# Second graph pass: a bf16 table of edge counts instead of gathered h2 rows

**Trace summary.** How to read it: one execution, slowest core, us unless ns; L and a number is a source line. 1 busy time by engine, 2 the same in 40 slices (tenths; PEclk the granted TensorE clock), 3 DMA queues, 4 the chain that set the end, 5 groups by cost and what they waited for, 6 DMA issues and landing times. The chain is left out here.

```text
span 3772.2 us, 77714 instructions
## 1 busy us (share of the span) xinstructions
PE 3278.8 (87%) x18548; PEld 2787.5 (74%) x18548; DVE 2473.6 (66%) x6708; ACT 1579.6 (42%) x3670; POOL 2396.4 (64%) x2440
## 2 busy tenths in 40 slices
PE   5899999999999999985799976777777777729997
PEld 3799999999999999973588854555555555518886
DVE  6699998888888877777322245666666666652444
ACT  6566666666666666635688842000000000023232
POOL 1356777777777777667777776777777777740000
PEclk9999999999999999996899988999999999969999
DMA  5333333333333333301000013333333333300000
GB/s 148 85 84 83 84 84 84 85 84 85 85 85 84 84 86 85 83 10 28 2 1 1 1 32 88 105 105 105 105 105 105 105 105 106 106 19 16 17 19 29
DMA packets 331444, 265.16 MB, mean 70 GB/s; under 512 B 250311, under 2 KB 280068, under 8 KB 331259
## 3 DMA queue, kind: packets, MB, share of 16 engines
q0 software_dynamic: 100816, 207.58, 19.6%
q1 hardware_dynamic: 225172, 52.63, 7.0%
q10 hardware_dynamic: 5396, 4.32, 0.4%
HBM read 241.68 MB, written 21.99 MB: 70 GB/s over the span
## 5 line engine op out<-in xcount | busy, mean ns | idle before, releaser
L594 POOL DMA_INDIRECT W<-h,erec x1564 | 1518.7, 971 | 673.8 <-issue 396.6
L1082 PE MATMUL bank<-W 128*128 128x256 f32 x3128 | 779.7, 392 | 231.5 <-DMA W<-h,erec 228.9
L1082 PEld LDWEIGHTS bank<-W 128*128 128x128 f32 x3128 | 564.2, 190 | 447.0 <-issue 353.5
L949 PE MATMUL bank<-m_sb,W 128*128 128x256 f32 x3128 | 738.1, 379 | 0.0
L949 PEld LDWEIGHTS bank<-m_sb,W 128*128 128x128 f32 x3128 | 593.5, 190 | 76.9
L599 POOL DMA_INDIRECT rec_s<-R x506 | 522.7, 1033 | 154.2 <-issue 154.2
L1656 DVE SCALAR_TENSOR_TENSOR X<-bank,rs,X 128x256 f32 x782 | 342.3, 479 | 360.2 <-PE bank L1082 359.8
L690 ACT ACTIVATE st<-st (+5 forms) x13 | 2.9, 220 | 1087.7 <-DVEq L1218 1087.6
L743 ACT ACTIVATE W<-bank 128x512 f32<-128x512 f32 x391 | 233.5, 597 | 525.2 <-PE bank L949 522.5
L960 PEld LDWEIGHTS bank<-W 128*128 128x128 f32 x3128 | 410.4, 192 | 21.6 <-DVE W L1358 1.5
L936 PE MATMUL bank<-W,m1e 101*128 101x128 f32 x3128 | 415.0, 276 | 0.0
(11 more groups left out here) (299 smaller groups left out, 3923.1 us busy)
## 6 DMA issues: line engine op xcount, KB each, us to landing
W<-h,erec POOLq DMA_INDIRECT x1564
attr<-in_edge_attr SPq DMA_DIRECT2D x390, 50.0 KB, 1.8
h<-W SPq DMA_DIRECT2D x100, 128.0 KB, 1.7
rec_s<-R POOLq DMA_INDIRECT x506, 2.1
erec<-rec_d SPq DMA_DIRECT2D x391, 3.0 KB
erec<-rec_s SPq DMA_DIRECT2D x391, 3.0 KB, 1.8
out_x<-W SPq DMA_DIRECT2D x24, 256.0 KB, 2.1
rec_s<-srec,sidx POOLq DMA_INDIRECT x294, 2.2
```

Of the source, the lines that this page charges most:

```text
L594: eng.indirect_dma_start(out=Gt[:, a % GSET, g, :], out_offset=None, in_=table[:, :], in_offset=where).then_inc(s_out[a % GSET], 16)
L949: ins = eng.matmul(bank[4 + b][:, g * H:(g + 1) * H], S1[:, b, k, g * P:(g + 1) * P], m2_sb[:, k, :], start=False, stop=(k == 1 and g == G ...
L1082: ins = eng.matmul(bank[b][:, j * H:(j + 1) * H], hot, Gt[:, a % GSET, g, :], start=(g == 0), stop=(g == GRP - 1))
```

**Timings so far.**

| what | value |
|---|---|
| median of three runs | 3772.84 us |
| the profiled execution, its own time | 3773.85 us |
| span of its trace | 3772.2 us |
| busy PE / PEld / DVE / ACT / POOL | 3278.8 / 2787.5 / 2473.6 / 1579.6 / 2396.4 us |
| bytes moved, mean rate over the span | 265.16 MB, 70 GB/s |

**Task.**

```python
def _L1_gnn_ref(x, W, edge_index):
    N = x.shape[0]
    loops = jnp.arange(N, dtype=edge_index.dtype)
    src = jnp.concatenate([edge_index[0], loops])
    dst = jnp.concatenate([edge_index[1], loops])
    deg = jax.ops.segment_sum(jnp.ones_like(src, dtype=x.dtype), src, num_segments=N)
    deg_rsqrt = jax.lax.rsqrt(deg)
    vals = deg_rsqrt[src] * deg_rsqrt[dst]
    h = x @ W.T
    msgs = vals[:, None] * h[dst]
    return jax.ops.segment_sum(msgs, src, num_segments=N)
...
x = x + _L0_gnn_ref(_layernorm(x, axis=-1), edge_index, edge_weight, edge_attr_50, ...)
x = x + _L0_ffn_ref(_layernorm(x, axis=-1)[None], ...)[0]
x = x + _L1_gnn_ref(_layernorm(x, axis=-1), L1_gnn_W, edge_index)
x = x + _L1_ffn_ref(_layernorm(x, axis=-1)[None], ...)[0]
```

**Modification.** The sum over edges is written as a matrix product: the output of a block of `src` nodes is the sum over blocks of `dst` nodes of (count table, transposed) times (`h2`). The count table holds, for each pair (dst, src), how many edges join them; it lies in DRAM as 6400 x 8192 bf16, of which 6272 x 6272 are used.

- During the first pass ScalarE's DMA queue zeroes the table, 128 rows per turn of eight supertiles (each DMA writes 128 x 6272 bf16 from one zero tile). VectorE, in place of the ranking, works on 34 cuts of 128 x 23 edges: it counts by comparison with the neighbours up to 39 places away how often an edge's pair occurs, with halving sums. GpSimd scatters the 2-byte counts (782 scatters of 128; 294 of them in the pass).
- `h2` is split into three bf16 parts in SBUF (`H3`), which takes two more instructions per tile on ScalarE and two on VectorE. The store of `h2` to DRAM stays.
- The second pass has four groups of 13, 12, 12 and 12 blocks of `src`. In a group, for each of 49 blocks of `dst`, SyncE loads 128 x 1664 (or 1536) counts, and TensorE multiplies each 128 x 128 block with the three 128 x 256 parts, accumulating in PSUM: 49 x 49 x 3 = 7203 bf16 matmuls. At the end of a group VectorE adds the sums to `X`. Nothing is gathered.
- The schedules of the second pass that were computed before it are left out. The old way stays as the other branch for inputs that the table does not suit; with these inputs the new branch is the one taken.

```diff
...
+GROUPS = ((0, 13), (13, 25), (25, 37), (37, 49))
...
-    FIRST_TURNS = TILES // BURST
-    MIDDLE_TURNS = FIRST_TURNS + TILES // 5
-    ORDER_TURNS = MIDDLE_TURNS + TILES // 2
-    MOVE_FROM, MOVE_TO = FIRST_TURNS + 1, (NT - LSET) // LSET
+    MOVE_FROM, MOVE_TO = 5, (NT - LSET) // LSET
     MOVED = MOVE_TO - MOVE_FROM
     HEAD = EARLY * (MOVED + 1)
-    FRONT = EARLY * (MIDDLE_TURNS + 2 - MOVE_FROM + 1)
-    assert ORDER_TURNS <= MOVE_TO and 2 * (HEAD - FRONT) <= COLS and 6 * FRONT <= COLS and 2 * BURST == 4 * (LSET - 3)
+    CUTS = -(-E // (P * CUT))
+    SCATTERS = CUTS * CUT
+    SPAN = CUT + 2 * NEAR
+    BLOCKS = GROUPS[-1][1]
...
+    pair_d = nc.dram_tensor("pair_d", (SCATTERS * P + 2 * NEAR,), I32, kind="Internal").ap()
+    count_d = nc.dram_tensor("count_d", (NPAD, LINE), BF16, kind="Internal").ap()
+    count_cells = count_d.rearrange("d (s e) -> (d s) e", e=1)
...
+        H3 = [XT[:, k, :].bitcast(BF16)[:, 0:NPAD * 2].rearrange("p (t n) -> p t n", n=H) for k in range(2)]
+        H3.append(R[:, 0:NPAD].bitcast(BF16).rearrange("p (t n) -> p t n", n=H))
+        Ab = W[:, 0:LSET * 832].bitcast(BF16).rearrange("p (a n) -> p a n", a=LSET)
+        rest1 = W[:, 4096:5120].rearrange("p (a n) -> p a n", a=NSET)
...
             def loads2(count, narrow):
+                if narrow:
+                    def load_counts(g, k, u):
+                        lo, hi = GROUPS[g]
+                        j, n = u * LSET + k, BLOCKS * g + u * LSET + k
+                        wait(eng, e2["agg"], n - LSET + 1)
+                        eng.dma_start(Ab[:, (k + BLOCKS * g) % LSET, 0:(hi - lo) * P],
+                                      count_d[bass.ds(j * P, P), lo * P:hi * P]).then_inc(s_in2[(k + BLOCKS * g) % LSET], 16)
+                    for g in range(len(GROUPS)):
+                        for k in range(LSET):
+                            load_counts(g, k, 0)
+                        with eng.Fori(1, BLOCKS // LSET) as u:
+                            for k in range(LSET):
+                                load_counts(g, k, u)
+                        for k in range(BLOCKS // LSET * LSET, BLOCKS):
+                            load_counts(g, k, 0)
+                    return
...
-            def scatter_src(place, record, s_done):
-                eng.indirect_dma_start(out=rec_s[:, :], out_offset=bass.IndirectOffsetOnAxis(ap=place, axis=0),
-                                       in_=record, in_offset=None).then_inc(s_done, 16)
+            def scatter_count(cell, many, s_done):
+                eng.indirect_dma_start(out=count_cells[:, :], out_offset=bass.IndirectOffsetOnAxis(ap=cell, axis=0),
+                                       in_=many, in_offset=None).then_inc(s_done, 16)
...
-                    scatter_src(sidx[:, j:j + 1], srec[:, j, :], s_scat[h])
+                        if h == 0:
+                            eng.wait_ge(s_blank, (u - 2) * 16)
+                            standing(eng, apart_pool)
+                    scatter_count(sidx[:, j:j + 1], smany[:, j:j + 1], s_scat[h])
...
             def gathers2(count, narrow):
-                steps(eng, lambda k, u, do: gather(k, u, erec, s_rec2, e2["agg"], 1, h2, s_g2), ("gather", 0),
+                if narrow:
+                    return
...
+            def fill_blank(j):
+                eng.wait_ge(s_blank, j * 16)
+                eng.dma_start(count_d[bass.ds(j * P, P), 0:BLOCKS * P].rearrange("p (k n) -> p k n", k=4),
+                              blank.bitcast(BF16).unsqueeze(1).to_broadcast([P, 4, BLOCKS * P // 4])).then_inc(s_blank, 16)
+
+            def blank_next(j, u):
+
+                if j == 0:
+                    fill_blank(u + 1)
...
+                    wait(eng, p2["rest"], t - NSET + 1)
+                    flat = lambda v: v[:, bass.ds(t, 1), :].rearrange("p a n -> p (a n)")
+                    eng.activation(flat(H3[0]), bank[4 + a][:, 0:H], ACT.Copy, scale=rs[:, bass.ds(t, 1)])
                     eng.activation(ob[:, a, :], bank[4 + a][:, 0:H], ACT.Copy,
                                    scale=rs[:, bass.ds(t, 1)]).then_inc(p2["out"], 1)
-
-            steps(eng, node2, ("copy", 0), ("out", 3), count=TILES, per=NSET, ahead=NSET)
+                if "mid" in do:
+                    t, v, a = at(k, u, -5, per=NSET)
+                    eng.wait_ge(p2["rest"], t + 1)
+                    eng.activation(H3[1][:, bass.ds(t, 1), :].rearrange("p a n -> p (a n)"), rest1[:, a, :],
+                                   ACT.Copy).then_inc(p2["mid"], 1)
+
+            steps(eng, node2, ("copy", 0), ("out", 3), ("mid", 5), count=TILES, per=NSET, ahead=NSET)
...
-            schedule(2)
-            eng.wait_ge(s_mq, 3)
-            eng.matmul(bank[6][:, 0:NT], vcast[:, :], from_q, start=True, stop=True)
-            eng.matmul(bank[7][:, 0:NT], vcast[:, :], to_q, start=True, stop=True).then_inc(s_sched, 1)
             node_products(p2)
...
             def products2(count, narrow):
-                blocks = 2 if narrow else 1
+                if narrow:
+                    def counted(g, k, u, last=False):
+                        lo, hi = GROUPS[g]
+                        j, slot = u * LSET + k, BLOCKS * g + k
+                        a, v = slot % LSET, slot // LSET + u
+                        begin = isinstance(j, int) and j == 0
+                        eng.wait_ge(s_in2[a], v * 16 + 16)
+                        for i in range(hi - lo):
+                            half, final = i % 2, last and (i % 2 == 1 or i == hi - lo - 1)
+                            if begin and g and half == 0:
+                                before = GROUPS[g - 1]
+                                eng.wait_ge(e2["add"], min(before[0] + i + 2, before[1]))
+                            for n in range(3):
+                                ins = eng.matmul(bank[i // 2][:, half * H:(half + 1) * H], Ab[:, a, i * P:(i + 1) * P],
+                                                 H3[n][:, bass.ds(j, 1), :].rearrange("p a n -> p (a n)"),
+                                                 start=begin and half == 0 and n == 0, stop=final and n == 2)
+                        ins.then_inc(e2["agg"], 1)
+                    for g in range(len(GROUPS)):
+                        counted(g, 0, 0)
+                        with eng.Fori(0, BLOCKS // LSET - 1) as u:
+                            for k in range(LSET):
+                                counted(g, k + 1, u)
+                        for k in range(BLOCKS - LSET, BLOCKS):
+                            counted(g, k, 0, k == BLOCKS - 1)
+                    return
...
-            def order_first(j, u):
...
+            def counts(j, u):
+
+                m, done = u - 2, (u - 2) * 16 + 2
+                own = pair[:, NEAR:NEAR + CUT]
+                if j == 0:
+                    eng.wait_ge(s_near, 96)
+                    eng.wait_ge(s_fill, done)
+                    eng.tensor_scalar(pair, near[:, bass.ds(m, 1), :].rearrange("p m n -> p (m n)"), (1 << 24) - 1, None,
+                                      ALU.bitwise_and).then_inc(s_fill, 1)
+                if j == 1:
+                    eng.wait_ge(s_fill, done + 1)
+                    around = bass.AP(pair.tensor, pair.offset + 1, [pair.ap[0], [1, 2 * NEAR - 1], [1, CUT]])
+                    eng.tensor_tensor(equal, around, own.unsqueeze(1).to_broadcast([P, 2 * NEAR - 1, CUT]),
+                                      ALU.is_equal).then_inc(s_fill, 1)
+                both = lambda at, n: bass.AP(equal.tensor, equal.offset + at * CUT, [equal.ap[0], [NEAR * CUT, 2], [1, n * CUT]])
+                for slot, k, at_, n in ((2, 2, 20, 19), (3, 3, 10, 10), (3, 4, 5, 5), (4, 5, 3, 2), (4, 6, 1, 1), (4, 7, 2, 1)):
+                    if j == slot:
+                        eng.wait_ge(s_fill, done + k)
+                        eng.tensor_tensor(both(0, n), both(0, n), both(at_, n), ALU.add).then_inc(s_fill, 1)
...
-                      count=count, fills=((0, FIRST_TURNS, order_first, first_end),
-                                          (FIRST_TURNS, MIDDLE_TURNS, order_middle, middle_end),
-                                          (MIDDLE_TURNS, ORDER_TURNS, order_rest, order_end)))
-
-            eng.sem_inc(s_fill, 1)
+                      count=count, fills=((0, 2, None, None), (2, 2 + CUTS, counts, None)) if narrow else ())
...
-            schedule(chain, 1, 2)
...
-            blocks_of_supertiles()
...
+                if "rest" in do:
+                    t, v, a = at(k, u, -4, per=NSET)
+                    eng.wait_ge(p2["out"], t + 1)
+                    wait(eng, s_low, t - NSET + 1)
+                    eng.tensor_tensor(rest1[:, a, :], ob[:, a, :], H3[0][:, bass.ds(t, 1), :].rearrange("p a n -> p (a n)"),
+                                      ALU.subtract).then_inc(p2["rest"], 1)
+                if "low" in do:
+                    t, v, a = at(k, u, -6, per=NSET)
+                    eng.wait_ge(p2["mid"], t + 1)
```

(124 more changed lines are left out.)

314 lines of the change are left out of this document (143 added, 171 removed).

**Effect.** Change in run time: -4.4%.

The kernel after takes 3604.96 us, the median of four runs (3603.45 to 3617.86), against 3774.68 us of the kernel before on the same chip (four runs, 3772.43 to 3776.86): a ratio of 0.9558, 95% interval 0.9535 to 0.9581. The prediction said 3605 us. The profiled execution of the kernel after is the longest of its four, 3617.86 us with a span of 3616.2 us, so its stretches sum to some 12 us more than the median.

What follows compares the result with a forecast made beforehand. The prediction took the second pass as bounded by the gathers and the first by PE. Its terms summed as 3773 - 987 + 778 + 20 + 25 - 15 + 10 = 3604 us; it predicted 3605 us, range 3560 to 3700.

Steps and rivals of the forecast that it cites:

- TensorE's pace: Second pass: 7203 bf16 matmuls of 256 columns at an estimated 108 ns each, weight loads hidden, 778 us in place of 987.
- The way to a slower kernel: Second pass: each bf16 weight load is not hidden and adds 32 ns; pass about 1010 us, whole some 3835 us.
- the loads of the count table: Second pass: 79 MB need 100 GB/s; expected to keep up, since the old pass moved 105 GB/s.
- the first load, the stops between the groups and the last additions: Second pass: draining PSUM between groups and at the end, with the first load, adds 20 us.
- The making of h2: Before the second pass: VectorE rises to about 1.76 us a tile; 50 tiles cost 20 us more, put at 25 us.
- The schedules left out: Before h2 is made: leaving out the second pass's schedules gives back about 15 us.
- The first pass: Bound by PE, 400 of 400 us busy; lighter VectorE work brings nothing, zeroing 79 MB beside the gathers may cost 10 us.

**Why the prediction was right.**

The second pass set the result. It was bounded by GpSimd's issue of two gathers per supertile of 256 edges, 2.53 us, without a wait between them; with one of the two left out the pass fell from 988 to 796 us, and the whole kernel from 3775 to 3578 us. The change removes the gathers of this pass and puts 7203 bf16 products in their place, and the pass now takes 794 us from first to last product: 194 us less, against 170 us in the median of the whole kernel. This is the main cause.

**TensorE's pace.** The prediction estimated 108 ns for a bf16 product of 256 columns, half of an f32 instruction, with the weight load hidden. Measured: 1764 products in 193.31 us, 109.6 ns, the loads of 98 ns each beside them. The way to a slower kernel that it had named, weight loads that aren't hidden (some 1010 us for the pass), did not come. That products pace the pass, and not the loads of the count table, was shown by leaving out a third of the products: the pass fell to 534.8 us with TensorE busy for 494 of 500 us and the loads at 147 to 150 GB/s. The products were put at 778 us and took 791; the first load, the stops between the groups and the last additions were put at 20 us and took some 12.

**The making of h2.** Two more instructions per tile on VectorE were to make it the slower engine, 1.76 us a tile, and 50 tiles 20 us longer. That was nearly right: 18 us longer, with VectorE busy for 46.1 of 50 us in the middle of the stretch. The schedules left out were to "give back about 15 us"; they gave 20.7. And a term was missing. Before, GpSimd's scatter of edge records outlasted the tiles by 5 us, and its DRAIN at the barrier took 8.7 us more, so 15.5 us passed from the last tile to the first load of the second pass. Now GpSimd is done before the tiles are, and it is 1.9 us. The stretch became 19 us shorter, where 10 us more were forecast.

**The first pass.** This is the term that failed. The prediction took the pass as bound by TensorE, busy for 400 of 400 us, expected nothing of VectorE's lighter work and put 10 us for the zeroing of 79 MB. In the profiled execution the pass grew by 45 us (1473.7 to 1518.5); by the medians of the kernel with and without VectorE's comparison it is worth 32 us (3605 against 3573). The prediction made no account of the other engines' time per turn. GpSimd was nearly full: a turn of eight supertiles cost it 29.9 us of 30.2. VectorE's work became lighter in sum, but in 34 turns it got a comparison of two operands of 1817 elements, 2.04 us long, and a DMA that GpSimd starts to issue beside it ends only after it: the issue took 2.25 us on average in place of 0.96, and those beside the halving sums up to 1.3 us. The mean gather went from 983 to 1035 ns and GpSimd's turn to 30.9 us. Without the comparison and its sums the pass took 1476.0 us and the kernel 3573 us, with all the zeroing and all seven scatters a turn; with four scatters a turn in place of seven, and all of VectorE's work kept, 1475.3 us and 3572 us. So GpSimd's time per turn is the cause.

How it reaches TensorE is read from the traces, not tested by itself: SyncE stood longer for the scatters (242.8 us in place of 155.0) and sent attribute loads late, and TensorE idled for 25.8 us, nearly all of it for these loads. The sum of SyncE's stops alone doesn't measure the loss, since with 27% of the zeroing they came to 383.9 us while TensorE waited for 15.0 us. Another 19.0 us are the same products keeping TensorE busy longer. A part of that is the granted clock: four times in this pass it was at 0.50, the lower level of 1.2 GHz, for 3.4 us, each time within a microsecond behind a wait of TensorE of 1.2 to 2.3 us; the kernel before has no such stretch in the pass.

The zeroing alone costs next to nothing: without the comparison, and with all of the zeroing, the pass took 1476.0 us against 1473.7 before the change. With the comparison, sending it in eight pieces changed nothing (1519.5 us). Writing 27% of it brought the pass to 1498.8 us, but not because the traffic lengthens an issue: one that begins while VectorE is idle takes 0.96 us with all the zeroing and 0.97 us with 27% of it. In both runs each of the 34 comparisons held up one issue; with less zeroing that issue began later beside it, 1.09 us in place of 0.63 us after its start on average, and so took 1.79 us in place of 2.25. Why it began later is open.

So the median came out within a microsecond of the sum partly by luck: two misses, 22 to 35 us too low in the first pass and 29 us too high before the second, nearly cancel, and so do the two smaller ones within the second pass, 13 us too low and 8 us too high. The pace of the second pass, on which the gain rests, was right by itself.

**What to carry to other kernels.**

Trading scattered row reads for a dense table pays when the engine that issues the gathers is the bound and TensorE has gaps: here 6272 x 6272 counts, nearly all zero, beat 782 gathers. Before calling side work free, add up every engine's time per turn of the loop, issue gaps included; an engine that the page shows at seven or eight tenths can have 1% to spare. And when side work is moved onto VectorE, its longest single instruction with two operands in SBUF can matter more than the sum, if GpSimd issues DMAs in the same loop.

**What the runs showed of the hardware.**

A VectorE instruction with two operands in SBUF holds up a DMA that GpSimd starts to issue while it runs: issues begun 0.21 and 0.36 us into a comparison of 2.04 us both ended 0.82 us after its end, and so took 2.65 and 2.50 us in place of 0.95. Each of the 34 comparisons of the first pass held up one issue in this way, and the issue ended 0.81 to 0.87 us after the comparison. In the kernel before the same is seen at a smaller size: an issue begun 0.04 us into a predicated copy of 0.73 us took 1.49 us. It is the start of the issue that is sensitive: in the first pass of the kernel before, 46 issues began in the 0.3 us ahead of a VectorE instruction of 0.68 us with two operands in SBUF, and none took more than 0.97 us. And the second operand has to be in SBUF: in the kernel after, none of 470 issues begun beside instructions of the same length with one operand in PSUM took more than 1.00 us (one begun at 819.85, 0.49 us into such an instruction, took 0.96 us).

The Trainium skill, "SBUF — State Buffer", section "Who interferes with whom", states that a VectorE instruction with two SBUF inputs contends with GpSimd's reads of SBUF; the 2.50 and 2.65 us agree. The same section infers that such an instruction leaves the issue of DMAs alone; these rows say otherwise for gathers and scatters by an index in SBUF.

GpSimd's DRAIN at a barrier took 8.7 us behind a long run of scatters in the kernel before and 6.7 us in the kernel after; there it cost nothing, since the tiles ended 14 us later.

Weight loads of the whole array in bf16, 98 ns each by the profile, hide beside products of 256 columns, in runs of 1764 and 1911 pairs. The Trainium skill, "TensorE: Matmul & The Clock Gate", section "Back-to-back issue gap", gives N / 2.4 + 2.5 ns as the gap of a single product of N columns at the full clock, without its load: 109.2 ns at 256 columns, an estimate worked out from it. The trace has 109.6 ns with the loads. A scatter of 128 elements of 2 bytes costs GpSimd as much as one of 12-byte records, 1045 against 1033 ns in the feed-forward block.
